# Loading the expert numbers of a routed feed-forward layer one at a time inside TensorE's loop

## The edit

The 23 registers are no longer filled ahead of the first `up`. Slot tile 0 always has expert 0 and the last slot tile uses expert 7, so both are given as constants. Each other tile's number is loaded by its own instruction: tile 1's after the matmuls of `up(0)`, tile j + 2's after the matmuls of `up(j + 1)`. The wait for `et_ok` stands after `up(0)`.

```diff
-            expert_reg = [pe.alloc_register(f"expert{n}") for n in range(SLOT_TILES)]
-
-            def expert_numbers():
-
-                pe.wait_ge(s["et_ok"], 1)
-                for n in range(0, SLOT_TILES, 6):
-                    m = min(n + 6, SLOT_TILES)
-                    pe.load(expert_reg[n:m], ti[0:1, n:m])
-                return [pe.snap(r, min_val=0, max_val=E - 1) for r in expert_reg]
+            of = {0: 0, SLOT_TILES - 1: E - 1}
+
+            def expert_number(j):
+
+                if j not in of and j < SLOT_TILES:
+                    reg = pe.alloc_register(f"expert{j}")
+                    pe.load([reg], ti[0:1, j:j + 1])
+                    of[j] = pe.snap(reg, min_val=0, max_val=E - 1)
...
             shared_down(LATE - 1)
-            of = expert_numbers()
...
             up(0, up_weights(of[0]))
+            pe.wait_ge(s["et_ok"], 1)
+            expert_number(1)
             gathered(2)
             for j in range(SLOT_TILES):
                 if j + 1 < SLOT_TILES:
                     up(j + 1, up_weights(of[j + 1]))
+                    expert_number(j + 2)
                 if j + 3 < SLOT_TILES:
                     gathered(j + 3)
                 hidden(j)
```

## The computation

```python
h = tok(x, W, b, pos_emb)                       # 64 x 16 tokens of 256
h = h + attn(layernorm(h), ...)                 # 16 heads, causal, latent keys and values
xt = layernorm(h).reshape(-1, 256)
scores = softmax(xt @ gate_w.T)                 # 8 experts
_, idx = top_k(scores + gate_bias, 2)
weights = take_along_axis(scores, idx, axis=1)
for e in range(8):
    gate_e = sum(where(idx == e, weights, 0.0), axis=1)
    y += gate_e[:, None] * ((silu(xt @ w1[e].T) * (xt @ w3[e].T)) @ w2[e].T)
z = silu(xt @ sw1.T) * (xt @ sw3.T) @ sw2.T     # the shared expert
h = h + y + z
```

## Baseline

| | |
|---|---|
| Median of 3 runs | 221.01 us (220.76 to 224.43) |
| Profiled execution: own time, span in the trace | 220.21 us, 218.4 us |
| TensorE matmuls busy | 200.3 us (92% of the span) |
| VectorE busy | 147.0 us (67%) |
| ScalarE busy | 97.1 us (44%) |
| GpSimd busy | 79.0 us (36%) |
| Granted TensorE clock, mean | 0.991 of full speed |
| Chain that ended last | TensorE 66%, VectorE 13%, DMA 9%, issue 4%, ScalarE 4%, GpSimd 2% |

### One profiled run, no edit

The page is one execution under the profiler, slowest core; times in us unless marked ns, Lnnn a source line. Parts: engine busy times, 40 slices in busy tenths (PEclk is TensorE's granted clock), DMA queues, the critical chain, the costliest instruction groups (busy, mean ns, idle before and its releaser), DMA issues.

```text
span 218.4 us, 4096 instructions
## 1 busy us (share of the span) xinstructions
PE 200.3 (92%) x1418; PEld 149.4 (68%) x1418; DVE 147.0 (67%) x393; ACT 97.1 (44%) x250; POOL 79.0 (36%) x117
## 2 busy tenths in 40 slices
PE   7967899999999999998979987399999999998993
PEld 3635677787878766556636685388888888886472
DVE  0255577887886898686698977069966655664264
ACT  2013663664666586464633312044445445544220
POOL 9235131513324161012000027136777777634200
PEclk9999999999999999999999999799999999999999
DMA  6990247265726535544000003111333233311394
GB/s 224 362 394 27 37 102 222 46 201 127 243 43 188 131 88 119 127 157 168 24 0 0 3 2 98 48 48 48 104 109 105 96 96 102 93 61 59 112 345 171
DMA packets 28867, 25.82 MB, mean 118 GB/s; under 512 B 19120, under 2 KB 22192, under 8 KB 28720
## 3 DMA queue, kind: packets, MB, share of 16 engines
q1 hardware_dynamic: 24480, 16.80, 26.2%
q0 software_dynamic: 2208, 6.03, 8.9%
q10 hardware_dynamic: 2160, 2.74, 3.6%
HBM read 19.39 MB, written 6.16 MB: 117 GB/s over the span
## 4 chain that ended last, share of the span: by engine, by line
PE 66%; DVE 13%; DMA 9%; issue 4%; ACT 4%; POOL 2%; ACTq 1%; SPq 0%; DVEq 0%; POOLq 0%
PE bank L894 39%; PE bank L900 9%; PE bank L915 7%; PE bank L972 7%; DMA xt<-xp 4%; DMA blk<-y_rows 3%; PE bank L1095 2%; DVE we13l L706 2%; PE bank L1139 2%; ACT blk L458 1%; DVE kr L858 1%; DMA qc<-xn_rows,tb 1%; DMA y_rows<-ks,tb 1%; DVE we2l L706 1%; DVE kr L855 1%
## 5 line engine op out<-in xcount | busy, mean ns | idle before, releaser
L358 POOL TENSOR_TENSOR st<-st,cst 128x1 f32<-128x1 f32 x24 | 14.6, 607 | 62.9 <-DVE st L591 62.9
L894 PE MATMUL bank<-we13h,xgT 128*128 x92 | 30.1, 409 | 3.8 <-issue 3.5
L894 PE MATMUL bank<-wgs,xn2T 128*128 128x512 f32 (+1 forms) x96 | 33.1, 476 | 0.0
L458 ACT ACTIVATE blk<-bank,cst 128x256 f32<-128x256 f32 x64 | 25.0, 483 | 7.4 <-PE bank L900 7.4
L855 DVE SCALAR_TENSOR_TENSOR kr<-qr,bank 128x256 f32<-128x256 f32 x23 | 9.6, 419 | 21.7 <-ACT qr L550 21.7
L405 POOL DMA_INDIRECT qc<-xn_rows,tb x12 | 12.4, 1032 | 30.8 <-DVE tb L832 27.4
L915 PE MATMUL bank<-wemb,xt 128*128 128x256 f32 x96 | 23.2, 383 | 0.2 <-DMA xt<-xp 0.2
L894 PEld LDWEIGHTS bank<-wgs,xn2T 128*128 128x128 f32 x96 | 15.7, 191 | 10.7 <-issue 10.5
L550 ACT ACTIVATE qr<-bank 128x256 f32<-128x256 f32 x23 | 8.8, 383 | 29.5 <-PE bank L894 29.5
L894 PEld LDWEIGHTS bank<-we13h,xgT 128*128 128x128 f32 x92 | 16.2, 195 | 6.3 <-issue 4.4
L894 PE MATMUL bank<-we2h,ehT 128*128 x92 | 20.5, 304 | 0.0
(11 more groups left out here) (146 smaller groups left out, 408.2 us busy)
## 6 DMA issues: line engine op xcount, KB each, us to landing
we<-w_e SPq DMA_DIRECT2D x8, 512.0 KB, 4.3
xt<-xp SPq DMA_DIRECT2D x7, 384.0 KB, 4.4
we<-w_e SPq DMA_DIRECT2D x8, 256.0 KB, 4.5
blk<-y_rows SPq DMA_DIRECT2D x4, 512.0 KB, 5.4
wgs<-w_gs SPq DMA_DIRECT2D x1, 1032.0 KB, 9.7
v_rows<-blk ACTq DMA_DIRECT2D x8, 128.0 KB, 2.7
blk<-v_rows SPq DMA_DIRECT2D x64, 16.0 KB, 2.3
xn_rows<-xn SPq DMA_DIRECT2D x8, 128.0 KB, 1.9
```

The lines of the kernel that those rows point to most:

```text
L358: nc.gpsimd.tensor_tensor(st[u][:, src + 1:src + 2], st[u][:, src:src + 1], cst[:, C_MHALF:C_MHALF + 1], ALU.pow).then_inc(s[tag + "_rstd" ...
L458: m = nc.scalar.activation(kx[u][:, :, hd, :], pj[u][1][:, 0:D].rearrange("p (a k) -> p a k", k=T), ACT.Copy, scale=cst[:, C_HEAD + hd:C_H ...
L894: m = nc.tensor.matmul(dst, a, b, start=n == 0, stop=n == len(pairs) - 1)
```

## Expected

TensorE was taken to set the time where the change acts: 221.0 us less 5.0 (3.5 of idle time, 1.5 of slow clock) gives 216.0; with 0.4 allowed for the loop's loads, 216.4 us, range 215.0 to 221.0.

## Timing with the edit

Change in run time: -2.7%.

The kernel after takes 215.20 us in the median of 4 runs (214.35 to 215.76), the kernel before 221.16 us in the median of 4 (220.76 to 224.43). The ratio is 0.9733, 95% interval 0.9686 to 0.978: faster by 2.2 to 3.1%. The profiled execution after took 215.76 us with a span of 213.9 us, at a mean granted clock of 1.000.

A forecast was written before the change was run, and what follows sets the result against it.

The forecast's parts named there:

- 3.5 us of idle time go: Ahead of slot tile 0's first product, TensorE's idle time put down to "issue" disappears: 3.5 us.
- 1.5 us of slow clock go: At slot tile 0's first product, the clock granted at 0.65 returns to full, saving 1.5 us.
- forecast sum of 5.0: At slot tile 0's first product: 3.5 us of idle time and 1.5 us of slow clock go, 5.0 us in all.
- the allowance for the loop's loads: Inside the loop, 21 single loads are nearly all hidden by matmuls issued before; 0.4 us allowed in sum.
- VectorE's work of the first tiles moves along, and so does all that follows: First tiles' VectorE work hangs on the first product and moves along with everything after: 221.0 - 5.0 = 216.0 us.
- A load in the loop costs nothing only if issued matmuls cover it: In the loop, a tile takes 2.53 us with TensorE never idle; matmuls issued before a load must keep the array busy.
- The price of a load: From the four old loads' 3.54 to 8.75 us: 0.9 to 2.2 us each if per instruction, 0.15 to 0.4 if per register.
- That product names a fixed expert and needs no register: Slot tile 0's first product, needing no register, can start at about 136.29 us and end near 137.7 instead of 142.8.
- The forecast of the other side: Without sequencer lead, each of 21 loop loads leaves half a microsecond's gap, 10.5 us, time 226.5 us; slower by over 2%: 0.15.

## Afterwards

### Why the prediction was right

It forecast 216.4 us with a range of 215.0 to 221.0; the kernel after takes 215.20 us, faster by 2.2 to 3.1%, near the low end of that range. Its mechanism holds: the loads of the expert numbers left TensorE idle ahead of its loop. Some of its sizes do not, and part of the measured gain is a clock loss that differs from run to run.

**The main cause.** Before the change, TensorE's sequencer executed four block loads, of five or six of the 23 expert numbers each, between the last shared product and the loop's first product. They and the register steps behind them kept it from issuing matmuls for 5.6 us (134.2 to 139.83 us in the trace). The matmuls already issued lasted until 136.29, so the array stood idle for 3.54 us, and everything in the loop waited for this one product. The change ends this by standing the loads apart, each behind issued work. Runs of other arrangements show that it is how much load time stands in one place, against the issued work in front of it: with the four block loads moved behind the first product, 2.50 us of idle time remained in the new place and the kernel took 218.5 us; with 23 single loads in the old place the idle time grew to 7.27 us and the kernel took 224.9 to 226.6 us, apart from one run of 410.57; with single loads spread through the loop it was 215.0 to 215.3 us in the medians of three arrangements (a tile ahead of the use, as in the change; the same with tile 0's number loaded too; directly ahead of the use). With the four block loads, the time from the first load to the next matmul behind them was 5.4 to 5.7 us in four kernels, and the idle time was what issued work left of it: 3.54 us with 2.1 us covered, 2.50 with 2.9, and 1.62 with 4.0, where 12 matmul calls were added ahead of the loads.

**"3.5 us of idle time go."** Right. The gap before the first product is gone from the trace. The prediction put the four loads into that gap, though its bounds for their time allowed an earlier start; in the trace the first load and most of the second ran beside the shared product, and the gap held the end of the second, the last two (0.82 and 1.24 us) and the register steps.

**"1.5 us of slow clock go."** Right in the profiled execution: the first product took 2.92 us before and 1.38 us after. But the term is not a constant. Over the runs of the kernel before that the experiments' ratios rest on, it took 218.8 to 219.3 us where its mean granted clock was 0.999 or 1.000, 220.2 to 220.6 at 0.992 and 221.4 to 221.5 at 0.984. The kernel after took 214.4 to 215.8 us at 0.998 to 1.000. So, as an estimate from these runs, some 3.7 us are the idle time alone (218.9 - 215.2, with the medians of the two groups), and slow clock adds between nothing and 2.5 us, by run. Not all of that need lie at this gap: with tile 0's number loaded by a single load as well, and no gap, one execution had a mean clock of 0.992 because the clock fell at 20 to 24 us. The prediction took its 1.5 from a single trace, in which the clock was at half for 3.4 us; the median moved by 5.96 us against the forecast sum of 5.0 (its central 4.6, with the allowance for the loop's loads). This variable term is the likeliest reason for the difference, though the interval (4.9 to 6.9 us) just holds 5.0; the clocks of the four runs of the kernel before that the result rests on were not recorded, so this is not shown. The idle time alone, 3.7 of 218.9 us, would be 1.7%. So the gain came out over 2% with the help of the slow clock that most runs of the kernel before with a recorded clock had; that a term read from one trace was met, and passed, is in part luck.

**"VectorE's work of the first tiles moves along, and so does all that follows."** Right. ScalarE's start on the first product came 4.51 us earlier, the place where TensorE takes the pace over from VectorE 4.59 us, the mid-loop tile 4.59, and the span was 4.5 us shorter. None of it was given back later.

**"A load in the loop costs nothing only if issued matmuls cover it."** Right, and they do. A single load takes 0.30 us; in mid-loop a tile takes 2.54 us against 2.53 before. With each load directly ahead of the product that uses it, the kernel still took 215.0 us and a tile 2.53 us, so the small difference is not the loads' price. The page "Advanced Engine Details and Errata" of the Trainium skill, section "Sequencer and Instruction Queues", says that the sequencer pushes engine instructions into a queue, and starts executing a control instruction in its own microcode. This trace agrees: the four loads began at 134.2 us, while the shared product's eight matmuls were executed from 134.40 to 136.29.

**The price of a load.** Here the prediction was loose. It gave 0.9 to 2.2 us for a load if the price is per instruction and 0.15 to 0.4 us if it is per register, with a start at 131.08 us, when the numbers were ready, as the upper bound. The block loads began only at 134.2 and took 0.82 to 1.48 us each, 4.7 us from the first start to the last end, or 0.20 us per register; a single one takes 0.30, and 23 single ones in a row took 8.5 us. So the price is nearer to one by register than to one by instruction, but a register loaded alone costs more than its share of a block. What was dear is the row of four, 4.7 us against 2.1 us of issued work. Whether block loads of up to 1.5 us would hide as well as single ones, each behind a product of the loop, no run tried.

**The late start of the loads** is something the prediction did not explain. The numbers were ready 3.1 us earlier, but the first load came 0.1 us after the gathered rows had arrived that transposes ahead of it in the program wait for (134.08 and 134.2). It was the same in three other kernels with a load directly behind the shared product: 134.31 and 134.4 with the constant alone, 136.04 and 136.1 with 23 single loads, 136.04 and 136.1 with one load ahead of the first product. Whether that wait itself or the work queued behind it holds the load back is not shown. Loads placed ahead of this wait might hide in it; no run tried that.

**"That product names a fixed expert and needs no register."** True, but not a cause, though the prediction tied the early start to it. With the constant alone and the loads left in place the ratio was 1.0003 (0.9948 to 1.0057) and 3.39 us of idle time stayed; with tile 0's number loaded as well, by a single load ahead of its product, the kernel took 215.3 us.

**The forecast of the other side** (a gap at each of 21 loads, 226.5 us) did not come about: no such gap is in the trace.

### What to carry to other kernels

Time in a TensorE row that is put down to "issue" can be the sequencer's own work: look for register loads in the instructions that read the index tile, add them up, and set the sum against the matmuls that have been issued when they start. Cut such loads into pieces that are shorter than the issued work in front of them, and stand the pieces apart: 23 single loads in a row were dearer than four blocks. Apart, their exact place, and saving one of them by a constant, mattered little here. A product at the head of a pipelined loop can be worth the whole gap in front of it, and a gap there can cost the clock as well, in some runs more than in others. When a gain is partly clock, compare runs at the same mean clock too, and look in the trace for where the clock fell.

### What the runs showed of the hardware that was not expected

- The same idle time does not always cost the clock. With 3.54 us of idle time ahead of the loop's first product the clock was at half for 3.4 us, and with 7.27 us through the first product; with 2.50 us and 1.62 us it stayed at full in the profiled executions. Yet runs of the kernel before, with the same loads in the same place, had mean clocks of 1.000, 0.992 and 0.984, with times up to 2.7 us apart.
- Two profiled executions lost clock long before the loop as well, at 20 to 24 us (0.67 and 0.62), where the other six were at full clock.
- Loads of six registers took 0.82 to 1.49 us, the load of five 1.24 us, and loads of one register 0.30 us, with 0.37 us from one to the next; the first single load of a kernel took about 0.5 us.
- The first load started not when its data were ready but 3.1 us later, 0.1 us after the rows that the matmuls ahead of it wait for had arrived.
